# Experts' second product: weights stand, 512 token columns move, VectorE turns the results

## What was changed

In the second product the operands change places for all experts but the last: 128x128 blocks of `w_value` are loaded as weights, and the 512 tokens of one `f` move, so a bank holds 128 output features x 512 tokens. VectorE turns each bank in blocks of 32x32 into `yo`, in the next expert's time, and the store, now four DMAs with runs of 32 floats, puts the blocks in their places. The squares of the odd `f` move to ScalarE. The last expert keeps the old form. VectorE's loop over experts 2 and 3 is written out.

```diff
@@ def store(e, u):   (SyncE)
                 sp.wait_ge(o_ready, (e + 1) * 2)
-                sp.dma_start(yrows[bass.ds(e * C, C), :].rearrange("(s p) d -> p s d", p=P),
-                             yo[:, u, :, :]).then_inc(y_out[u], 16)
+                for i in range(4):
+                    sp.dma_start(yrows[bass.ds(e * C, C), :].rearrange("(j a) (o i c) -> i a o j c", a=Q, i=4, c=Q)[i],
+                                 yo[i * Q:(i + 1) * Q, u, :, :].rearrange("a s d -> a (s d)")
+                                 .rearrange("a (o j c) -> a o j c", o=K, c=Q)).then_inc(y_out[u], 16)
@@ def project(e, u, last=False):   (TensorE)
                     pe.wait_ge(hid_lo, e * FT + f + 1)
-                    for s in range(ST):
+                    for o in range(0 if last else K):
+                        for a, b in ((HI, HI), (HI, LO), (LO, HI)):
+                            mm = pe.matmul(OB[2 * u + o][:, :], wvr[:, u, b, f, o * P:(o + 1) * P], hidr[:, a, f, :],
+                                           start=f == 0 and (a, b) == (HI, HI), stop=f == FT - 1 and a == LO)
+                    for s in range(ST if last else 0):
@@ ScalarE
             def high_sq(e, f):
-                act.wait_ge(sq_ready, e * FT + f + 1)
+                act.wait_ge(sq_odd if f % 2 else sq_even, e * 2 + f // 2 + 1)
+            def relu(e, f):
+                act.wait_ge(h_mm, e * FT + f + 1)
+                wait_past(act, sq_odd if f % 2 else sq_even, e * 2 + f // 2)
+                act.activation(hrel[:, f % 2, :], HB[f % 2][:, :], ACT.Relu).then_inc(rel_ready, 1)
+            def square(e, f):
+                act.wait_ge(rel_ready, e * FT + f + 1)
+                wait_past(act, hid_lo, e * FT + f - 1)
+                act.activation(hsq[:, 1, :], hrel[:, 1, :], ACT.Square).then_inc(sq_odd, 1)
@@ def expert(e, u, sent, ahead, last=False):   (ScalarE)
-                for f in range(FT):
-                    (relu of f, high_sq of f - 1)
-                high_sq(e, FT - 1)
+                relu(e, 0)
...
+                wait_past(act, o_mm, e)
+                relu(e, 1)
+                high_sq(e, 0)
+                square(e, 1)
+                relu(e, 2)
+                high_sq(e, 1)
+                relu(e, 3)
+                high_sq(e, 2)
+                square(e, 3)
+                high_sq(e, 3)
...
                 if ahead is not None:
                     high_key(e + 2, u, ahead)
-                if last:
-                    act.wait_ge(o_half, 1)
-                else:
-                    act.wait_ge(o_mm, e + 1)
-                wait_past(act, y_out[u], sent * 16)
+                if not last:
+                    return
+                act.wait_ge(o_half, 1)
+                act.wait_ge(y_out[u], sent * 64)
@@ VectorE
+            def square(e, f):
+                dve.wait_ge(rel_ready, e * FT + f + 1)
+                wait_past(dve, hid_lo, e * FT + f - 1)
+                dve.tensor_tensor(hsq[:, 0, :], hrel[:, 0, :], hrel[:, 0, :], ALU.mult).then_inc(sq_even, 1)
+            def turn_out(e, u, o, sent):
+                dve.wait_ge(o_mm, e + 1)
+                wait_past(dve, y_out[u], sent * 64)
+                dve.transpose(yo[:, u, 2 * o:2 * o + 2, :].rearrange("p s d -> p (s d)"), OB[2 * u + o][:, :])\
+                   .then_inc(o_ready, 1)
@@ def expert(e, u, n, key=True, last=False):   (VectorE)
-                for f in range(FT):
-                    (square of f, low_sq of f - 1)
+                square(e, 0)
+                if last:
+                    early_low(EARLY + 1)
+                if e > 0:
+                    turn_out(e - 1, 1 - u, 0, n - 1 + u)
+                low_sq(e, 0)
+                if e > 0:
+                    turn_out(e - 1, 1 - u, 1, n - 1 + u)
+                square(e, 2)
+                low_sq(e, 1)
+                low_sq(e, 2)
                 if not last:
                     turn_in(e + 1, 1 - u, n + u)
                 low_sq(e, FT - 1)
```

More of the change, by code:

```diff
@@ L220, in build @@
         einT_mm, ein_hi, ein_lo = sem("einT_mm"), sem("ein_hi"), sem("ein_lo")
-        h_mm, rel_ready, sq_ready = sem("h_mm"), sem("rel_ready"), sem("sq_ready")
+        h_mm, rel_ready = sem("h_mm"), sem("rel_ready")
+        sq_even, sq_odd = sem("sq_even"), sem("sq_odd")
         hid_hi, hid_lo = sem("hid_hi"), sem("hid_lo")
@@ L994, in high_on @@
                    .then_inc(xr_hi, 1)
-            def expert(e, u, sent, ahead, last=False):
-                for f in range(FT):
[L998 to L1007, removed]
-                high_sq(e, FT - 1)
+            def relu(e, f):
[6 more added lines that the diff above has]
+                act.activation(hsq[:, 1, :], hrel[:, 1, :], ACT.Square).then_inc(sq_odd, 1)
+            def expert(e, u, sent, ahead, last=False):
+                relu(e, 0)
+                if isinstance(e, int) and e == 7:
+                    high_on(EARLY, EARLY)
+                if last:
+                    act.wait_ge(value_lo, E)
+                    high_on(EARLY + 1, 0)
+                wait_past(act, o_mm, e)
[8 more added lines that the diff above has]
+                high_sq(e, 3)
                 if last:
@@ L1430, in _ @@
             dve.wait_ge(x1_ready, T)
-            TT = bank[0:2]
+            TT, OB = bank[0:2], bank[4:8]
             def low_in(e):
@@ L1451, in turn_in @@
                        .then_inc(einT_mm, 1)
-            def expert(e, u, n, key=True, last=False):
-                for f in range(FT):
[L1456 to L1465, removed]
+            def square(e, f):
[7 more added lines that the diff above has]
+                   .then_inc(o_ready, 1)
+            def expert(e, u, n, key=True, last=False):
+                square(e, 0)
+                if last:
+                    early_low(EARLY + 1)
[7 more added lines that the diff above has]
+                low_sq(e, 2)
                 if not last:
@@ L1478, in _ @@
             expert(1, 1, 0)
[L1479 to L1482, removed]
+            for e in range(2, E - 2):
                 if e == 5:
@@ L1514, in _ @@
             early_low(EARLY + 4)
-            dve.wait_ge(y_out[0], 16 * (E // 2))
+            dve.wait_ge(y_out[0], 64 * (E // 2))
             dve.wait_ge(y_half, 16)
-            dve.wait_ge(y_out[1], 16 * (E // 2))
+            dve.wait_ge(y_out[1], 64 * (E // 2 - 1) + 16)
             dve.tensor_scalar(leak[:, :], vec[:, V_AL, :], -1.0, 1.0, ALU.mult, ALU.add).then_inc(leak_ready, 1)
@@ L1733, in _ @@
             pool.wait_ge(key_lo, E)
-            pool.wait_ge(y_out[0], 16 * (E // 2))
+            pool.wait_ge(y_out[0], 64 * (E // 2))
             pool.wait_ge(y_half, 16)
-            pool.wait_ge(y_out[1], 16 * (E // 2))
+            pool.wait_ge(y_out[1], 64 * (E // 2 - 1) + 16)
             for n in range(-AHEAD, NP + 2):
```

## The program it belongs to

```python
h = relu(xk @ w_key[e]) ** 2      # 512 tokens x 256 -> 512 tokens x 512
y = h @ w_value[e]                # 512 tokens x 512 -> 512 tokens x 256
```

## Where the time went without the edit

| what | value |
|---|---|
| median of three runs | 768.46 us |
| profiled execution, its own time | 768.36 us |
| its span | 766.6 us |
| TensorE (PE) busy | 755.0 us, 98% |
| VectorE (DVE) busy | 629.1 us, 82% |
| ScalarE (ACT) busy | 508.3 us, 66% |
| 400 to 455 us (experts), PE / DVE / ACT busy | 55.00 / 50.48 / 42.11 us |
| same stretch, granted clock, DMA share | 1.00, 0.67 |
| square on VectorE (L1460), mean | 692 ns |
| relu on ScalarE (L1000), mean | 599 ns |
| turn of 128x512 on VectorE (L1450), mean | 702 ns |
| eviction of a result bank on ScalarE (L1025), mean | 596 ns |
| rest of w_key on VectorE (L1215, 128x1024), mean | 1213 ns |

### Its profile

One profiled execution on the slowest core, in us unless ns is written; L12 is line 12 of the kernel. 1 busy time (PEld: TensorE's weight loads), 2 busy tenths in 40 slices (PEclk: granted clock), 3 DMA queues, 4 the chain that ended last, 5 costly groups with the idle time before them and its releaser, 6 DMA issues.

```text
span 766.6 us, 18468 instructions
## 1 busy us (share of the span) xinstructions
PE 755.0 (98%) x6078; PEld 733.1 (96%) x6078; DVE 629.1 (82%) x1453; ACT 508.3 (66%) x1222; POOL 224.5 (29%) x233
## 2 busy tenths in 40 slices
PE   8999999999999999999999999999999999999996
PEld 8999999999999999999999999998999999999996
DVE  5788777777777777868898999897899888888883
ACT  6455655555555556677777777765788777776773
POOL 2111664333333333400000000007433434444311
PEclk9999999999999999999999999999999999999999
DMA  9956675463333333257666666613586877889954
GB/s 330 336 141 173 177 191 144 123 174 98 82 82 82 82 83 82 77 147 215 165 185 201 183 173 192 165 56 97 132 189 153 174 170 164 185 198 202 183 108 70
DMA packets 177719, 118.12 MB, mean 154 GB/s; under 512 B 128002, under 2 KB 153097, under 8 KB 177538
## 3 DMA queue, kind: packets, MB, share of 16 engines
q1 hardware_dynamic: 166626, 91.96, 44.2%
q0 software_dynamic: 10608, 24.77, 15.0%
q10 hardware_dynamic: 432, 0.79, 0.3%
HBM read 61.12 MB, written 56.49 MB: 153 GB/s over the span
## 4 chain that ended last, share of the span: by engine, by line
PE 91%; DVE 4%; DMA 2%; ACT 1%; issue 1%; SPq 0%; DVEq 0%; ACTq 0%; POOLq 0%
PE bank L493 36%; PE bank L514 31%; PE bank L652 12%; PE bank L638 11%; DMA wsrc<-smats 1%; DMA ein<-rows 1%; DMA rows<-ein,slot_i 0%; DVE pre L1559 0%; DVE xs L1548 0%; DVE wr_g L1215 0%; ACT h L1083 0%; DVE rr L1529 0%; DVE x3s L1215 0%; DVE pos L1203 0%; DVE bank L1239 0%
## 5 line engine op out<-in xcount | busy, mean ns | idle before, releaser
L493 PE MATMUL bank<-h,wm 128*128 128x128 f32 x2032 | 251.0, 277 | 0.5 <-ACT h L1077 0.3
L493 PEld LDWEIGHTS bank<-h,wm 128*128 128x128 f32 x2032 | 237.5, 192 | 3.0 <-ACT h L1077 0.8
L514 PE MATMUL bank<-xsp,wr_g 128*128 128x256 f32 x1152 | 166.6, 289 | 0.3 <-DVE wr_g L1215 0.2
L514 PEld LDWEIGHTS bank<-xsp,wr_g 128*128 128x128 f32 x1152 | 144.3, 189 | 0.7 <-DVE wr_g L1215 0.4
L1711 POOL DMA_INDIRECT yrow<-yrows,slot_i x64 | 69.2, 1081 | 218.7 <-DMA yrows<-yo 191.5
L1662 POOL TENSOR_TENSOR xs<-xs,h 128x256 f32<-128x256 f32 x63 | 45.5, 723 | 185.7 <-DVE h L1399 177.7
L652 PEld LDWEIGHTS bank<-wvr,hidr 128*128 128x128 f32 x768 | 94.3, 192 | 1.2
L652 PE MATMUL bank<-wvr,hidr 128*128 128x256 f32 x768 | 94.7, 283 | 0.0
L638 PE MATMUL bank<-einr,wkr 128*128 128x512 f32 x384 | 90.1, 390 | 0.0
L638 PEld LDWEIGHTS bank<-einr,wkr 128*128 128x128 f32 x384 | 71.1, 188 | 14.1
L1671 POOL DMA_INDIRECT rows<-ein,slot_i x64 | 75.7, 1182 | 14.6 <-issue 11.5
(11 more groups left out here) (168 smaller groups left out, 1222.4 us busy)
## 6 DMA issues: line engine op xcount, KB each, us to landing
rows<-zeros SPq DMA_DIRECT2D x4, 2048.0 KB
wkv<-w_key SPq DMA_DIRECT2D x16, 512.0 KB, 4.3
wkv<-w_value SPq DMA_DIRECT2D x16, 512.0 KB, 5.0
out<-xs SPq DMA_DIRECT2D x31, 256.0 KB, 3.9
out<-h POOLq DMA_DIRECT2D x31, 256.0 KB, 4.4
turned<-quad SPq DMA_DIRECT2D x244, 32.0 KB, 1.8
ein<-turned SPq DMA_DIRECT2D x61, 128.0 KB, 2.1
ein<-rows SPq DMA_DIRECT2D x60, 128.0 KB, 2.9
```

Source lines behind the costliest of these rows:

```text
L493: mm = pe.matmul(dst(o), w[:, k, o * P:(o + 1) * P], rhs(k), start=start and o == 0 and k == 0, stop=k == K - 1, skip_group_check=True)
L514: mm = pe.matmul(pair_of(bk)[:, o, :, :], wr_of(m)[:, m % 3, a, k, o * P:(o + 1) * P], rhs(b, k), start=not seeds and (o, k, a, b) == (0, ...
```

## Forecast, written ahead of the run

It took a loop of store, weights and results at 11.8 us per expert, against TensorE's 11.22, as the bound: 768.5 + 7 - 1.5 = 774 us. It predicted 773 us, range 761 to 785.

## Timing with the edit

The kernel now needs 8.2% more time.

The kernel after takes 831.3 us (median of 4 runs, 830.8 to 834.0) against 768.4 us before: the ratio is 1.0823, 95% interval [1.081, 1.0837], 63 us slower. The profiled execution has a span of 829.0 us with a mean granted clock of 0.972, before 766.6 us and 0.998.

The account below looks back on a forecast made before the run.

Parts of the forecast that it names:

- The main cause: Expert stage: the next w_key load stands behind a late four-DMA store in SyncE's order, closing a loop of 11.8 us against 11.22.
- land 4.2 us later: Next expert's w_key load: from its issue at about 7.9 us after the first product starts to landing at 12.1.
- the receptance: Work on receptance between experts: about 0.3 us more on average, on top of the 11.5 us sum.
- the old slack: ScalarE's wait for w_key in the kernel before: 2.8 us to spare, claimed to be gone after the change.
- the 12 experts that it put in the loop: Some 12 of 15 experts lose 0.6 us each, +7 us; the three free ones gain 0.5 each.
- The issue term: SyncE, from VectorE's second turn to w_key's issue: 2.0 us for four store issues plus a gap of 0.5.
- The rest of the loop: After landing: ScalarE's rounding 1.06 us, VectorE's rest of the key 1.15, then square, turn, rest and turn 2.6.
- up to 10 us more: The store's 4,096 pieces of 128 B could make the weights land later still, adding up to 10 us to the time.
- The late place: Store ready some 5.4 us after the first product starts, not 1.58, so w_key goes out at 7.9 us, not 2.7.
- The gain: Second product as 24 matmuls of 512 columns: 0.50 us saved on each of 15 experts, 7.5 us, giving 761 us.
- way to the other side: Issue and landing a microsecond shorter, loop below 10.8 us, TensorE sets the period: 762 us; faster was given 0.34.

## Looking back

### Why the prediction was wrong

The prediction was 773 us, range 761 to 785, slower at 0.56. The time is 831.3 us: the direction was right and the size far off.

**The main cause was named, and it is the measured one.** SyncE issues in order. The next expert's weights were put out behind a store that became ready later, took four issues for one, and filled the queues with 4,096 runs of 128 B. Results, store, weights and the next results form a loop, and TensorE waits on it. With the loads of the weights issued ahead of the same store, and nothing else changed, the kernel takes 763.2 us and not 831.3; the loop falls from 16.08 to 10.95 us per expert. From the first of the loop's 14 loads of `w_key` to the last pass 142.6 us and not 212.2, which is all of the loss.

**The step that failed: the weights "land 4.2 us later".** The forecast added the loop up as 2.5 us from the second turn of the results to the issue of `w_key`, 4.2 until it lands, and 4.8 until the next second turn, 11.5 us in all and 11.8 with the receptance. The 4.2 was the landing of `w_key` in the kernel before. In its place stand 7.0 us on average, and 8.0 in the longest of twelve rounds.

First, ScalarE's wait for `w_key` counts both loads on one semaphore, so `w_value` ends it. With a semaphore for each, the time from issue to use fell to 4.9 us and the kernel to 804.2 us. The trace before did not show this as a wait, since there both loads had landed before ScalarE came; the two counts of 32 in the code did. It did have the landing of `w_value`, from 400 to 480 us:

```profile
wkv<-w_value SPq DMA_DIRECT2D x7, 512.0 KB, 4.9
```

Issued at 427.30 us, 0.55 behind `w_key`, it landed 5.5 us after `w_key`'s issue. ScalarE wanted it 9.7 us after the start of the first product, and `w_key` went out at 2.7, so the old slack was 9.7 - 2.7 - 5.5 = 1.5 us and not the 2.8 of the forecast. With 5.5 for 4.2 the forecast's own sum gives 13.1 us per expert and, for the 12 experts that it put in the loop, some 790 us, an estimate and already beyond its range.

Second, the weights queue behind the short runs: with runs of 1 KB at the same place the term fell from 7.0 to 5.8 us, and the kernel to 800.7. Third, the loads of the next tokens, which went out some 6.5 us after `w_key` before the change, now go out about 1.3 us after it and share the queues. No run changed this alone, so its share is not shown, but the trace points to it: from 440 to 442 us, just before `w_value` landed at 442.9, the DMA engines moved 1,187 packets under 512 B and only 23 of the weights' 4 KB.

**The issue term was also too small.** The forecast put four issues at 2.0 us and the gap behind them at 0.5, after four DMAs of 512 runs each. Four DMAs of 1,024 runs took 3.0 us, the gap was 0.7, and from the end of the second turn to the issue of `w_key` are 3.8 us on average. The rest of the loop nearly held: 4.8 us were forecast from rounding to the next second turn, and 4.9 measured where no receptance work lay between, 5.3 on average. So 11.8 us of sum became 16.1: 1.3 more in issue, 2.8 in landing, and 0.2 in the rest.

**The short runs were priced as a tail and were a main term.** The forecast gave them "up to 10 us more". Exchanging runs of 128 B for runs of 1 KB, with place and number of DMAs kept, is worth 831.3 - 800.7 = 30.6 us; and the kernel before with nothing but the changed store takes 791.8 us, 24 us slower. The number to look at was bytes per us of a full queue: at a DMA share near 1 the store moves 142 GB/s, the weights 335. The Trainium skill, "DMA: Bandwidth & Descriptors", section "Specifications", asks for at least 512 B in a transfer for line rate; the trace agrees, with 142 GB/s for runs of 128 B. In a loop of waits such a loss of rate is paid in full in every round, though the DMA engines are idle elsewhere: their share was 0.70 from 400 to 455 us in the slow kernel, and 0.84 in the fast one.

**The late place was right, and dearer than the forecast had it.** A store as before, one DMA with runs of 1 KB, at the late place takes 788.7 us: 25.5 more than with the loads first, and more than the 773 forecast for the whole change. The engines' new order costs nothing but this lateness of the results: with the loads first, VectorE is busy for 52.00 of 55 us, and TensorE is still never idle.

**The gain exists but is smaller than forecast.** The forecast saved 0.50 us per expert, 5.86 us of the second product against 5.36 of the first. With the loads first, an expert takes 10.91 us against 11.22, 0.31 less, and the whole kernel 763.2 against 767.8. The 5.86 and 5.36 were a misreading: they go from one start of weight loads to the next, and the weight loads run ahead of the matmuls by 0.22 us in the second product and by 0.12 in the first. The matmuls of the kernel before start at

```profile
424.19 5.63 PE L638 MATMUL bank<-einr,wkr 128*128 128x512 f32 x24
...
429.65 5.92 PE L652 MATMUL bank<-wvr,hidr 128*128 128x256 f32 x48
...
435.41 5.63 PE L638 MATMUL bank<-einr,wkr 128*128 128x512 f32 x24
```

so its products take 5.46 and 5.76 us, and 24 matmuls of 512 columns for 48 of 256 are worth 0.30. With the loads first the products take 5.44 and 5.47 us, which is that. The forecast's way to the other side, a loop short enough to leave TensorE in the lead and 762 us, is what the kernel does once the order of issues is changed, and what it didn't do by itself.

### What to carry to other kernels

When a change makes a store later or splits it, look at what the same issuing engine puts out behind it. A load that another engine will wait for belongs ahead of a store whose result is needed only much later: here this order alone is worth 68 us. Price a wait by all that its semaphore counts, and by what has been queued ahead of and beside it, not by the landing time of one DMA in a calmer trace. The Trainium skill, "DMA: Bandwidth & Descriptors", section "Rules for kernel authors", says to issue a DMA early and wait on it late. The run with the loads of the weights ahead of the store agrees: they go out 1.2 us after the first product's start, and no wait for them is left on ScalarE. When times between starts are compared, take starts of one kind: mixing them made a gain of 0.30 us look like 0.50. And where one round of a loop is read, take the mean of many beside it: 8.0 us in one round was 7.0 over twelve.

### What the runs showed of the hardware

- A DMA issue on SyncE took 0.36 us for `w_key` with 128 runs of 4 KB, 0.34 for a DMA of `ein` with 512 runs of 256 B, 0.42 for the store in one DMA with 512 runs of 1 KB, and 0.60 for one of the four stores with 1,024 runs of 128 B. Some 0.2 us pass between the issues of a group, so that four take 2.0 us for `ein` and 3.0 for the stores.
- A store in runs of 128 B moves 140 to 143 GB/s with the DMA engines at 0.92 to 0.96. That is 1,109 runs per us on 16 engines (142 GB/s over 128 B), or about 14 ns of an engine for each (16 x 0.95 / 1,109 us). This is an estimate: the DMA share reads up to 1.30 in a row below, so it is not strictly a share of time.
- TensorE's clock fell after a pause. In the kernel after, PE was idle from 439.8 us to 444.5 us, and the granted clock is 1.00 until 442, then 0.5, which is 1.2 GHz, until past 448 (columns: busy us of PE, weight loads, DVE, ACT, POOL; granted clock, DMA share, GB/s):

```profile
440.00:442.00 2.00, 0.00 (x0) 0.00 (x0) 0.00 (x0) 0.00 (x0) 0.00 (x0) 1.00 1.30 194
442.00:444.00 2.00, 0.00 (x0) 0.00 (x0) 0.00 (x0) 1.05 (x2) 0.00 (x0) 0.51 0.83 105
...
446.00:447.00 1.00, 1.00 (x4) 0.81 (x3) 0.93 (x2) 1.00 (x2) 0.00 (x0) 0.50 0.04 8
...
448.00:450.00 2.00, 2.00 (x8) 1.60 (x8) 1.29 (x2) 1.04 (x3) 0.00 (x0) 0.78 0.28 43
```

At the lower clock matmuls take longer, and the mean matmul of the first product rose from 390 to 447 ns. It isn't the cause of the loss. With runs of 1 KB in the store the granted clock was 1.00 from 400 to 455 us, and the kernel still took 800.7 us. And the loop closes over SyncE, the DMA queues, ScalarE and VectorE; from the rounding of the key at 442.95 us to the next second turn, a stretch at half clock, it took 4.9 us, and the forecast from rows at full clock was 4.8.
